# TensorE's stream of the images part: sixteen written-out images in place of four written out and a loop over pairs

## The diff under test

TensorE's stream of the images part is written out for all 16 images with constant image numbers; the streams of the four other engines keep their loops over pairs. The four images that were written out before, and the order of the matmuls, are the same.

```diff
             for i in range(IP):
                 invert(1, i)
-            turns(pe, body)
+            for b in range(B):
+                body(b, b % 2, b < B - 1, b < B - 2)
```

## The program it belongs to

```python
def layer0_conv(x):                      # x already group-normalised
    feats = concat([x, dh(x), dw(x)], axis=1)          # differences to the next row and column
    diff = einsum('bchw,oc->bohw', feats, conv_w) + conv_b
    xf = rfft2(x)                                      # 32 x 32 low modes at the top, 32 x 32 at the bottom
    top = einsum('bixy,ioxy->boxy', xf[:, :, :32, :32], w1)
    bot = einsum('bixy,ioxy->boxy', xf[:, :, -32:, :32], w2)
    return diff + irfft2(place(top, bot))

def layer1_conv(x):                      # x already group-normalised
    return conv3x3(x, weight, padding=1) + bias

x = x + layer0_conv(group_norm(x))
x = x + layer1_conv(group_norm(x))
```

## The kernel as it stood

| what | value |
|---|---|
| time, median of 3 runs | 3449.05 us |
| profiled execution: its own time | 3458.96 us |
| profiled execution: span | 3457.1 us |
| TensorE matmul busy | 2802.7 us (81%), x40520 |
| VectorE busy | 2978.5 us (86%) |
| ScalarE busy | 2132.8 us (62%) |
| GpSimd busy | 1658.8 us (48%) |
| mean granted clock of TensorE | 0.883 |
| instruction queues of the DMA (q8, q14) | 5.72 MB and 1.25 MB |
| start of the first and last of the 16 square roots between the layers | 1139.8 and 3373.5 us |

### Its profile

One profiled execution on the slowest core, in us unless ns is written; L12 is line 12 of the kernel. 1 busy time (PEld: TensorE's weight loads), 2 busy tenths in 40 slices (PEclk: granted clock), 3 DMA queues, 4 the chain that ended last, 5 costly groups with the idle time before them and its releaser, 6 DMA issues.

```text
span 3457.1 us, 100457 instructions
## 1 busy us (share of the span) xinstructions
PE 2802.7 (81%) x40520; PEld 1792.0 (52%) x40520; DVE 2978.5 (86%) x5744; ACT 2132.8 (62%) x2593; POOL 1658.8 (48%) x648
## 2 busy tenths in 40 slices
PE   3777767762328999999988999998999999899997
PEld 3766666752213546455454545545454554546555
DVE  7999999954459999999899899989889998989885
ACT  5888888867736555565555556555555655556544
POOL 4777777750034444444444444444444444444544
PEclk9877777675558999999999999999999999999998
DMA  6666666627754356373544627264462736447254
GB/s 199 202 200 200 198 204 197 208 68 131 142 87 86 88 117 155 62 186 70 140 109 95 164 55 186 68 140 111 93 164 56 186 69 137 111 93 172 63 136 99
DMA packets 491724, 453.34 MB, mean 131 GB/s; under 512 B 45141, under 2 KB 488917, under 8 KB 491222
## 3 DMA queue, kind: packets, MB, share of 16 engines
q1 hardware_dynamic: 491222, 446.36, 52.8%
HBM read 294.73 MB, written 142.61 MB: 127 GB/s over the span
## 4 chain that ended last, share of the span: by engine, by line
issue 28%; POOL 24%; DVE 9%; PE 8%; ACT 1%; POOLq 0%; DVEq 0%; ACTq 0%
POOL im_win L877 24%; PE ps L1162 5%; DVE im_mid L1006 4%; DVE im_x L991 2%; DVE im_bs L998 1%; PE ps L1143 1%; PE ps L1135 1%; DVE im_gi L977 1%; PE ps L1127 1%; PE ps L1178 1%; DVE im_xe L991 0%; POOLq L876 0%; ACT im_win L922 0%; ACT im_hn L919 0%; ACT im_gi L929 0%
## 5 line engine op out<-in xcount | busy, mean ns | idle before, releaser
L877 POOL TENSOR_TENSOR im_win<-im_hn,im_win 128x1028 f16<-128x1028 f32 (+1 forms) x512 | 1108.4, 2167 | 1319.5 <-ACT im_win L922 1315.2
L1162 PE MATMUL ps<-im_mid,im_lw 128*32 128x512 f16 x9792 | 1042.0, 370 | 103.6 <-DVE im_mid L1006 93.0
L1006 DVE COPY im_mid<-im_win 64x2080 f16<-64x2080 f16 (+2 forms) x1152 | 1019.2, 894 | 26.0 <-POOL im_win L877 17.9
L1162 PE MATMUL ps<-im_win,im_lw 128*32 128x512 f16 x9216 | 1035.8, 383 | 0.0
L1162 PEld LDWEIGHTS ps<-im_mid,im_lw 128*32 128x32 f16 x9792 | 674.2, 96 | 458.4 <-DVE im_mid L1006 121.7
L259 POOL TENSOR_TENSOR sp_lo<-sp_xt,sp_hi 128x2048 f16<-128x2048 f32 x128 | 522.2, 4080 | 225.2 <-DVE sp_hi L412 182.6
L922 ACT CAST im_win<-im_hn 128x1028 f16<-128x1028 f32 (+1 forms) x512 | 536.9, 1049 | 16.3
L991 DVE SCALAR_TENSOR_TENSOR im_x<-ps,im_q,im_x 128x1024 f32<-128x1024 f32 x384 | 492.8, 1283 | 41.7 <-PE ps L1162 30.3
L913 ACT ACTIVATE im_hn<-im_x,im_scc 128x1024 f32<-128x1024 f32 x192 | 238.5, 1242 | 357.6 <-PE ps L1143 333.1
L1162 PEld LDWEIGHTS ps<-im_win,im_lw 128*32 128x32 f16 x9216 | 455.2, 97 | 2.3
L1143 PE MATMUL ps<-im_win,im_lw 128*64 128x512 f16 x1536 | 443.1, 398 | 9.2 <-DVE im_mid L1006 9.2
(11 more groups left out here) (128 smaller groups left out, 3641.6 us busy)
## 6 DMA issues: line engine op xcount, KB each, us to landing
sp_xt<-in_x_dram SPq DMA_DIRECT2D x128, 1024.0 KB, 6.0
im_x<-in_x_dram SPq DMA_DIRECT2D x384, 256.0 KB, 5.0
out_dram<-im_x SPq DMA_DIRECT2D x384, 256.0 KB, 4.8
im_xe<-in_x_dram SPq DMA_DIRECT2D x128, 256.0 KB, 4.8
out_dram<-im_xe SPq DMA_DIRECT2D x128, 256.0 KB, 4.0
modes<-sp_xi SPq DMA_DIRECT2D x256, 32.0 KB, 4.2
modes_scratch<-mx_g SPq DMA_DIRECT2D x16, 512.0 KB, 8.5
im_gm<-modes_scratch SPq DMA_DIRECT2D x32, 256.0 KB, 6.1
```

The lines of the kernel that those rows point to most:

```text
L877: nc.gpsimd.tensor_tensor(win[a][:, 1, g0:g0 + GC, X0:X0 + W + 1 - a], hn[h][:, :, 0:W + 1 - a], win[a][:, 0, g0:g0 + GC, X0:X0 + W + 1 - ...
L1006: last = nc.vector.tensor_copy(to, of)
L1162: last = nc.tensor.matmul(ps[32 * j:32 * j + 32, bank, W * at:W * (at + count)], lw1[:, wl, j, dx, :], rhs, start=(dx == wl == xl == at == 0),
```

## A guess before measuring

TensorE was taken to set the pace at a turn's first operations. Removing five jumps saves 32 to 40 us, less 0 to 10 us (likeliest 4) given back by VectorE, leaving 31 us: 3418 us, range 3407 to 3428.

## Timing with the edit

Faster: a run takes 1.0% less time than it did.

| | before | after |
|---|---|---|
| time, median (lowest to highest) | 3450.53 us (3448.94 to 3454.34, 4 runs) | 3419.41 us (3412.41 to 3422.29, 4 runs) |
| ratio, 95% interval | | 0.9898 (0.9879 to 0.9917) |
| span of the profiled execution | 3457.1 us | 3419.5 us |
| the thirteen turns from GpSimd's first operation in image 1's to that in image 14's | 1233.14 to 3185.95 us | 1233.17 to 3148.43 us |

The kernel is faster by 1.02% by the ratio, which is 35.2 us of 3450.53 us; the interval allows 28.6 to 41.8 us (3450.53 times 0.0083 and 0.0121). The two medians lie only 31.1 us apart. Single runs of the kernel before scatter by more than the 4 us between these two figures: its profiled execution took 3458.96 us, and seven further runs 3448.57 to 3459.3 us, with a median of 3456.68 us. The means of all eleven unprofiled runs and of the four runs after give 0.9898 too.

The account below looks back on a forecast made before the run.

Parts of the forecast that it names:

- The price of a jump: TensorE's loop end at the image boundary: each jump back costs 6.4 to 8.0 us, five of them 32 to 40 us.
- Nothing expected from constant waits: TensorE's semaphore waits in the written-out images: comparing with constants was expected to gain nothing.
- 0 to 10 us given back through VectorE's own jump: VectorE's kept loop: some 2 us, hidden until now, come out at each of five boundaries, partly absorbed; likeliest 4 us.
- The way to a slower kernel: TensorE's straight stream: fetches under full DMA queues lose 7.6 us at all twelve boundaries, 53 us more, 3502 us; slower 0.02.

## Review

### Why the prediction was right, and which term of it was not

**The main cause.** TensorE's program jumped back five times in its loop over pairs of images, each time at a point where TensorE set the pace, and stood still until its queue went on behind the branch. The branch instruction took 4.9 to 6.3 us when it jumped and 0.083 us when it fell through; five jumps, 28.05 us on the queue, left the array idle for 23.2 us and then slow for another 10.9 us. The written-out stream has no jump, those five idle stretches are gone, and the five turns fell from 772.04 to 736.37 us. With the loop kept for all twelve images but only one jump in it the kernel took 3428.8 us, a ratio to the kernel before of 0.9929 against 0.9898 for no jump, and one turn alone was long (153.69 us against 146.93).

**The Trainium skill bears on it.** "Runtime: NRT & Kernel Launch", section "Instruction fetch mechanics", says that a taken branch whose target is outside the instructions held forces a fetch before execution can go on. The traces agree: the same branch instruction is 83 ns long when it falls through and 4.9 to 6.3 us when it jumps. That the engine waits for fetched instructions in this time is the rule's account; the instruction queue moved more packets with the jumps in (349 with five, 341 with one, 336 with none), which fits it, and no run varied the fetch alone. "Advanced Engine Details and Errata", section "Control Flow Timing", gives about 108 ns for a compare-and-branch; that fits the one that fell through, and is some fifty times too little for the five that jumped (median 5.8 us); here the measurement decides.

**The price of a jump, predicted at 6.4 to 8.0 us from one turn with a jump and its two neighbours.** Right: it is 6.8 us in the mean, in two parts. The stops were 23.2 us, 4.6 us each. Behind each stop the first two units of layer 0 ran slow: from the first matmul of the first unit to that of the third took 5.90 to 6.40 us, and 3.94 or 3.95 us in the kernel after, 10.9 us over the five. At the first jump, in the kernel before and then in the kernel after (start, us, operation, idle time before it):

```profile
1672.12 1.03 PE L1127 MATMUL ps<-im_iw,im_gi 128*128 128x256 f16 x4 [5.32 <-issue]
...
1675.78 0.87 PE L1127 MATMUL ps<-im_iw,im_gi 128*128 128x256 f16 x4
...
1678.02 0.61 PE L1127 MATMUL ps<-im_iw,im_gi 128*128 128x256 f16 x4
```

```profile
1666.75 0.61 PE L1127 MATMUL ps<-im_iw,im_gi 128*128 128x256 f16 x4
...
1668.72 0.61 PE L1127 MATMUL ps<-im_iw,im_gi 128*128 128x256 f16 x4
...
1670.69 0.61 PE L1127 MATMUL ps<-im_iw,im_gi 128*128 128x256 f16 x4
```

The granted clock over the 10 us behind this stop was 0.78, between its levels of 1.2 and 2.4 GHz, and is 1.00 there without the stop. Stops and slow units make 34.1 us, so that the idle time is about two thirds of the price. The five turns became 35.67 us shorter; the other 1.6 us are no part of the price: two of the five turns were long for another reason as well, told at the end of this section, and only one of them still is. The predicted upper end of 8.0 us holds the same 1.6 us: it set a turn of 154.83 us, one of these two, against a short one of 146.80 us. Against the long one of 148.43 us that turn gives 6.40 us, and its stop (3.96 us) and slow units (2.46 us) make 6.42 us.

**Nothing expected from constant waits.** Right: with one jump left and all twelve images still comparing semaphores with values worked out from the loop's register, the turns without the jump were 146.7 to 147.0 us, but for two of 148.3 and 148.5 us at the end; the changed kernel has turns of just these two lengths.

**0 to 10 us given back through VectorE's own jump, likeliest 4.** This is the term that was mis-sized. It was priced at some 2 us at each of the five boundaries, in part absorbed. The jump does come out, but by 1.1 us: VectorE stands 3.62 us in place of 2.48 us at such a boundary. But with VectorE's stream written out as well the turn stays at 146.92 us (146.94 with the jump), and the kernel took 3417.37 us, a ratio of 0.9889 (0.9871 to 0.9907), within the noise of 0.9898. So all of it is absorbed and nothing is given back. That the three pairs of PSUM banks absorb it was not varied; it fits that in the kernel after TensorE has no idle time from 1150 us on at L1127, a unit's first matmul, where it would wait for a free pair. Without this term the forecast's sum was 35 us, which is 3414 us and in the stated range too; the ratio gives 35.2 us (28.6 to 41.8 us), the stops and slow units in the trace 34.1 us, and the medians 31.1 us. That the forecast of 3418 us met the median of 3419.41 us to 1.4 us is therefore luck, and no evidence for the 4 us taken off: single runs of the changed kernel lie 10 us apart. The forecast's terms, 32 to 40 us less 0 to 10 us, give 3409 to 3427 us; its range is 1 to 2 us wider at either end.

**The way to a slower kernel, instructions starved by full DMA queues in straight code.** It was priced at 7.6 us a boundary, a figure that the forecast does not work out. It did not happen: in the kernel after no stop is left on a turn's first matmul at any boundary from 1150 us on, and TensorE is busy for 8.00 of the 8.00 us behind 1664 us, of which it was busy for 2.80 before, with a DMA share of 1.08. Nor do full queues make the jump: moved to where the DMA share is 0.02 it still took 3.3 to 3.6 us. It took 4.9 to 6.3 us at the old place, where the share was 1.03 to 1.11; whether the queues or the place make this difference was not varied.

**What decides is where the jump stands.** With all five jumps kept, but placed between the two layers, where TensorE waits for VectorE's copies anyway, the kernel took 3421.63 us, a ratio of 0.9901 (0.9884 to 0.9918) against 0.9898 for no jump at all. At the first jump the queue reached the branch 2.7 us before the array had finished, and the pause over the jump was 1.50 us long, against 1.40 us without one. The gain of writing the stream out is thus the gain of uncovering TensorE's array at the image boundary, and it can be had with the loop in place.

**What scatters the times.** In the kernel after, nine of the thirteen turns between images 1 and 14 are 146.7 to 147.0 us long and four are 148.2 to 148.6 us. Layer 1's start in one short turn and in one of the long ones, in the kernel after:

```profile
1746.00:1756.00 10.00, 10.00 (x191) 6.79 (x187) 9.47 (x14) 5.00 (x6) 4.36 (x2) 1.00 0.44 96
```

```profile
2479.80:2489.80 10.00, 10.00 (x171) 5.71 (x167) 8.69 (x12) 4.58 (x4) 4.24 (x2) 0.89 0.24 49
```

The long turn has a granted clock of 0.89 behind the pauses in front of layer 1 where the short one has 1.00. Each such turn costs about 1.6 us. The kernel before has six of them in the thirteen: the four between 148.3 and 148.5 us, and two of the five turns with a jump (154.83 and 155.08 us, with a clock of 0.84 at that place against 1.00 in the other three). Two long turns fewer are 3.2 of the 37.6 us between the two profiled spans; the jumps are 34.1 us of them. Over the five kernels the count in the one profile of each goes from two to six. What sets it was not followed, nor whether the change bears on it.

### What to carry to other kernels

Price a loop's edge on each engine from the trace: the branch instruction's own time, the idle stretch with no semaphore named behind it, and the slower clock after that. Write out the stream of the engine that sets the pace at the edge, or move its edge to a place where it waits for another engine anyway; both gave the same time here. The edge of an engine that waits at that point may stay: VectorE's cost nothing that shows. Those of ScalarE, GpSimd and SyncE stayed in every run and were not varied.

### What the runs showed of the hardware that was not expected

- The engines' jumps back differ much at the same boundary of the kernel before, though each comes at its own moment and so under its own load of the DMA engines. From the start of the branch to the next instruction of the queue it took 0.3 us on GpSimd (1661.0 to 1661.3 us), 2.6 on ScalarE (1659.9 to 1662.5), 3.4 on SyncE (1672.6 to 1676.0), 5.1 on VectorE (1666.9 to 1672.0) and 6.3 on TensorE. On TensorE the branch instruction's record holds this time, on the others it is 50 to 70 ns long and the time stands behind it. GpSimd's loop body is the short one, with 64 subtractions; no run varied a body's length.
- The longer program moved fewer instruction bytes. The instruction queue q8 of the kernel before, and then of the kernel after:

```profile
q8 instruction: 349, 5.72, 0.7%
```

```profile
q8 instruction: 336, 5.51, 0.7%
```

  The stream with five jumps moved 13 packets of about 16 KB more than the written-out one, and the kernel with one jump has 341, five more.
